# A cross-attention stage on one core: where the sums over turned probabilities stand among scores and turns, how many places hold turned probabilities, two buffers for results, and the pair loop written out

## The edit

- Every group's 36 sums are cut into two pieces of 18 (t from 0 to 6 and from 6 to 12), in all groups, and every piece stands between the scores and the turn; `behind` is gone. The last group of a sequence had its pieces behind the turns of steps 1 and 8 and in steps 2 and 9; it has them in steps 2 and 3, and 9 and 10.
- The projection of the pair before moves from step 3 to step 8 (to step 4 behind the last pair).
- Queries are asked in steps 1 (two), 5 and 7, where they were asked in 5, 7 and 10 (two).
- `prob_t` has five places, so that the units of a group lie side by side and in order; `keep_sums` is one copy for each group, where groups out of order took two.
- `on_t` becomes a list of two buffers, used by turns; the second is the memory of `g.xn`, which this stage does not read.
- All 16 pairs are written out on PE, DVE, ACT and POOL. SP's loop of loads stays.

```diff
-    su, total, R = nu // 2, nu * NP, 4
+    su, total, R = nu // 2, nu * NP, 5
...
-    place = (0, 1, 2, 3, 0, 1, 2, 3, 2, 0, 1, 2, 3, 1)
-    free_at = (-1, 0, 0, 0, 1, 1, 2, 2, 3, 3, 3, 4, 4, 5)
-
-    pieces = {4: (0, 0, 0, 0, 6, False), 5: (0, 0, 0, 6, 12, False), 6: (0, 0, 1, 0, 6, False),
-              7: (0, 0, 1, 6, 12, False), 8: (0, 0, 2, 0, 4, True), 9: (0, 0, 2, 4, 12, False),
-              11: (0, 1, 0, 0, 6, False), 12: (0, 1, 0, 6, 12, False), 13: (0, 1, 1, 0, 6, False),
-              0: (-1, 1, 1, 6, 12, False), 1: (-1, 1, 2, 0, 4, True), 2: (-1, 1, 2, 4, 12, False)}
-    ask_at = {5: (0,), 7: (1,), 10: (2, 3)}
+    place = (0, 1, 2, 3, 0, 1, 2, 3, 4, 0, 1, 2, 3, 4)
+    free_at = (-1, -1, 0, 0, 1, 1, 2, 2, 0, 3, 3, 3, 4, 4)
+
+    pieces = {4: (0, 0, 0, 0, 6), 5: (0, 0, 0, 6, 12), 6: (0, 0, 1, 0, 6), 7: (0, 0, 1, 6, 12),
+              9: (0, 0, 2, 0, 6), 10: (0, 0, 2, 6, 12), 11: (0, 1, 0, 0, 6), 12: (0, 1, 0, 6, 12),
+              13: (0, 1, 1, 0, 6), 0: (-1, 1, 1, 6, 12), 2: (-1, 1, 2, 0, 6), 3: (-1, 1, 2, 6, 12)}
+    ask_at, tail = {1: (0, 1), 5: (2,), 7: (3,)}, 4
...
-            with eng.Fori(0, NP // 2 - 1) as j:
-                for b in range(2):
-                    for u in range(nu):
-                        step(2 * j + b + 1, u, 1 - b)
-            for u in range(nu):
-                step(NP - 1, u, 1)
-            for u in range(4):
+            for i in range(1, NP):
+                for u in range(nu):
+                    step(i, u, i % 2)
+            for u in range(tail + 1):
                 step(NP, u, 0)
...
+        def projects(i, u):
+
+            return u == (tail if isinstance(i, int) and i == NP else 8) and among(i - 1, NP)
...
                 if live(i, u, 0):
                     scores(i, u, b)
-                if ready and not behind:
-                    sums(i + d, h, x, first, last)
-                if u == 3 and among(i - 1, NP):
-                    project(i - 1)
+                if u in pieces:
+                    d, h, x, first, last = pieces[u]
+                    if among(i + d, NP):
+                        sums(i + d, h, x, first, last)
+                if projects(i, u):
+                    project(i - 1, 1 - b)
...
-                if ready and behind:
-                    sums(i + d, h, x, first, last)
```

More of the change, by code:

```diff
@@ L902, in attend_heads @@
         bank_den, den = st.sb("bank_den", [P, 2, BANKS]), st.sb("den", [P, 2])
-        on_t = st.sb("on_t", [C, 2, width])
+        on_t = [st.sb("on_t", [C, 2, width]), g.xn[0:C, :, :].rearrange("p t d -> p (t d)").rearrange(
+            "p (b w) -> p b w", b=2)]
         ps_s = st.ps("ps_s", [P, BANKS, 512])
@@ L1025, in queries @@
                     pe.wait_ge(q_kept, n)
-                if q == 0 and up(i - 1):
-                    pe.wait_ge(out_kept, i - 1)
+                if q == 0 and up(i - 2):
+                    pe.wait_ge(out_kept, i - 2)
                 for h in range(hq):
@@ L1066, in sums @@
                 units = members[x]
-                at = min(place[su * h + m] for m in units)
+                at = place[su * h + units[0]]
                 out = ps_o[0:C, 0:len(units) * P].rearrange("p (m r) -> p m r", r=P)
@@ L1082, in sums, with project @@
                     m.then_inc(summed, 1)
-            def project(i):
+            def project(i, b):
                 pe.wait_ge(o_kept, 6 * (i + 1))
-                pe.wait_ge(q_kept, nq * (i + 2))
+                pe.wait_ge(q_kept, nq * (min(i + 3, NP + 1) if isinstance(i, int) else i + 3))
                 for h in range(heads):
-                    m = pe.matmul(ps_q[:, 0:PAIR], vo[0:C, h, :], on_t[:, :, h * L:(h + 1) * L],
+                    m = pe.matmul(ps_q[:, 0:PAIR], vo[0:C, h, :], on_t[b][:, :, h * L:(h + 1) * L],
                                   start=(h == 0), stop=(h == heads - 1))
@@ L1093, in step @@
             def step(i, u, b):
-                d, h, x, first, last, behind = pieces.get(u, (0, 0, 0, 0, 0, None))
-                ready = behind is not None and among(i + d, NP)
                 if live(i, u, 0):
                     scores(i, u, b)
-                if ready and not behind:
-                    sums(i + d, h, x, first, last)
-                if u == 3 and among(i - 1, NP):
-                    project(i - 1)
+                if u in pieces:
[4 more added lines that the diff above has]
+                    project(i - 1, 1 - b)
                 asks = ask_at.get(u, ()) if live(i, u, 0) else ()
@@ L1196, in high_part, with keep_sums @@
                                    ps_t[k][0:NK, :].rearrange("p (t r) -> p t r", t=GT), ACT.Copy).then_inc(high, 1)
-            def keep_sums(i, h, x):
+            def keep_sums(i, h, x, b):
                 n = 2 * i + h
                 act.wait_ge(summed, 3 * n + x + 1)
[L1202 to L1216, removed]
+                if h == 0 and x == 0 and up(i - 1):
+                    act.wait_ge(projected, i - 1)
+                m, k = members[x][0], len(members[x])
+                act.activation(on_t[b][:, h, m * P:(m + k) * P], ps_o[0:C, 0:k * P], ACT.Copy).then_inc(o_kept, 1)
             def out(i):
@@ L1225, in step @@
                     exps(i, u)
[L1226 to L1229, removed]
+                if u in pieces:
+                    d, h, x, _, last = pieces[u]
+                    if last == KT and among(i + d, NP):
+                        keep_sums(i + d, h, x, b if d == 0 else 1 - b)
+                if projects(i, u):
                     out(i - 1)
```

## What the kernel has to compute

```python
q = (x @ Wq).reshape(B, N, HEADS, DIM_HEAD).transpose(0, 2, 1, 3)
k = (context @ Wk).reshape(B, M, HEADS, DIM_HEAD).transpose(0, 2, 1, 3)
v = (context @ Wv).reshape(B, M, HEADS, DIM_HEAD).transpose(0, 2, 1, 3)
dots = jnp.einsum('bhnd,bhmd->bhnm', q, k) * SCALE
attn = jax.nn.softmax(dots, axis=-1)
out = jnp.einsum('bhnm,bhmd->bhnd', attn, v)
out = out.transpose(0, 2, 1, 3).reshape(B, N, inner)
return out @ Wo + bo
```

## Baseline

| | before |
|---|---|
| median of 3 runs (lowest to highest) | 4950.19 us (4949.07 to 4953.28) |
| the profiled execution: its own time | 4950.27 us |
| its span, first to last instruction | 4948.2 us |
| mean granted TensorE clock, share of full speed | 0.903 |
| busy: PE, PEld, DVE, ACT, POOL | 85%, 70%, 68%, 52%, 43% |
| this stage's first score and its last projection | 1321.7 us, 2874.9 us |

### Profiler output for the unedited kernel

One profiled execution on the slowest core, in us unless ns is written; L12 is line 12 of the kernel. 1 busy time (PEld: TensorE's weight loads), 2 busy tenths in 40 slices (PEclk: granted clock), 3 DMA queues, 4 the chain that ended last, 5 costly groups with the idle time before them and its releaser, 6 DMA issues. The chain is left out here.

```text
span 4948.2 us, 97541 instructions
## 1 busy us (share of the span) xinstructions
PE 4203.3 (85%) x31863; PEld 3482.7 (70%) x31863; DVE 3358.1 (68%) x6433; ACT 2556.5 (52%) x5682; POOL 2126.0 (43%) x2167
## 2 busy tenths in 40 slices
PE   5499999994699999999999967788799999959684
PEld 4277777773588888888888855566577777747573
DVE  4477777766566666667667678887677777755545
ACT  0066666652255555555555546666366666634341
POOL 0122222221466666667667646676122222214320
PEclk6599999996799999999999988888799999979796
DMA  7354454520110000001010010000445454410371
GB/s 254 88 116 102 109 111 100 115 62 10 34 29 25 25 25 24 25 25 29 20 30 25 15 35 18 17 1 0 93 107 113 103 113 110 97 45 0 86 183 40
DMA packets 102712, 316.74 MB, mean 64 GB/s; under 512 B 36390, under 2 KB 44888, under 8 KB 102424
## 3 DMA queue, kind: packets, MB, share of 16 engines
q1 hardware_dynamic: 98840, 294.71, 25.2%
q10 hardware_dynamic: 3584, 18.43, 1.0%
HBM read 146.07 MB, written 19.54 MB: 33 GB/s over the span
## 5 line engine op out<-in xcount | busy, mean ns | idle before, releaser
L998 POOL TENSOR_TENSOR a1m_prob<-a1m_prob,a1m_den 128x500 f32<-128x500 f32 x672 | 667.1, 1020 | 480.3 <-DVE a1m_den L1158 480.3
L1184 ACT ACTIVATE a1m_prob<-a1m_ps_s,a1m_neg_max 128x500 f32<-128x500 f32 x672 | 447.5, 675 | 663.7 <-DVE a1m_neg_max L1137 663.7
L1134 DVE TENSOR_REDUCE a1m_bank_max<-a1m_ps_s 128x1 f32<-128x500 f32 x672 | 452.1, 678 | 358.8 <-PE a1m_ps_s L1046 356.1
L715 DVE TENSOR_REDUCE a0m_bank_max<-a0m_ps_s 112x1 f32<-112x500 f32 x768 | 489.2, 669 | 153.3 <-PE a0m_ps_s L579 148.9
L715 DVE TENSOR_REDUCE a2m_bank_max<-a2m_ps_s 112x1 f32<-112x500 f32 x768 | 489.2, 669 | 148.8 <-PE a2m_ps_s L579 144.3
L1079 PE MATMUL a1m_ps_o<-a1m_prob_t,a1m_cn 125*96 125x256 f32 (+1 forms) x3456 | 539.7, 312 | 0.4 <-DVE a1m_prob_t L1146 0.4
L1079 PEld LDWEIGHTS a1m_ps_o<-a1m_prob_t,a1m_cn 125*96 125x96 f32 x3456 | 497.6, 171 | 35.2 <-issue 0.6
L1046 PE MATMUL a1m_ps_s<-a1m_cxt,a1m_qhi 96*128 96x500 f32 x1344 | 439.4, 409 | 28.8 <-issue 24.6
L798 ACT ACTIVATE a0m_prob_t<-a0m_ring 125x448 f32<-125x448 f32 x768 | 391.3, 545 | 97.1 <-PE a0m_ring L533 93.2
L798 ACT ACTIVATE a2m_prob_t<-a2m_ring 125x448 f32<-125x448 f32 x768 | 391.2, 545 | 95.2 <-PE a2m_ring L533 92.2
L1059 PE MATMUL a1m_ps_t<-g_ident,a1m_prob 128*125 128x128 f32 x2688 | 376.5, 287 | 69.4 <-DVE a1m_prob_t L1146 69.4
(11 more groups left out here) (768 smaller groups left out, 9107.8 us busy)
## 6 DMA issues: line engine op xcount, KB each, us to landing
a0m_ks<-a0m_k_hi SPq DMA_DIRECT2D x256, 187.5 KB
a2m_ks<-a2m_k_hi SPq DMA_DIRECT2D x256, 187.5 KB
a0m_ks<-a0m_k_lo SPq DMA_DIRECT2D x128, 187.5 KB
a2m_ks<-a2m_k_lo SPq DMA_DIRECT2D x128, 187.5 KB
ctx_t<-cprep_tr ACTq DMA_DIRECT2D x32, 562.5 KB
a0m_raw<-ctx_t SPq DMA_DIRECT2D x32, 562.5 KB
a1m_cxt<-ctx_t SPq DMA_DIRECT2D x32, 562.5 KB
a2m_raw<-ctx_t SPq DMA_DIRECT2D x32, 562.5 KB
```

What stands on the lines that cost most here:

```text
L715: dve.tensor_reduce(bank_max[:, h % 2, u, c:c + 1], ps_s[0:ur, c, 0:BK], AX.X, ALU.max).then_inc(maxed, 1)
L998: pool.tensor_tensor(prob[:, s, at], prob[:, s, at], den[:, s:s + 1].broadcast_to([P, BK]), ALU.mult).then_inc(divided, 1)
L1134: dve.tensor_reduce(bank_max[:, s, k:k + 1], ps_s[:, k, 0:BK], AX.X, ALU.max).then_inc(bank_maxed, 1)
L1184: act.activation(prob[:, s, k * BK:(k + 1) * BK], ps_s[:, k, 0:BK], ACT.Exp, bias=neg_max[:, s:s + 1], accum_out=bank_den[:, s, k:k + 1]). ...
```

## On the chip

Change in run time: -3.2%.

The changed kernel takes 4795.76 us (median of 4 runs, 4792.43 to 4798.91); the kernel before, in the same comparison, 4951.73 us (4 runs, 4949.07 to 4956.55). The ratio is 0.9684, with a 95% interval of 0.9667 to 0.9701.

What follows compares the result with a forecast made beforehand. TensorE's own order was taken to bound the later pairs. Order 75.5, jumps 44.6 and slow clock 32.7 sum to 152.8 us off 4950.27: forecast 4798 us, range 4788 to 4832.

Steps and rivals of the forecast that it cites:

- The bound: In the 15 later pairs TensorE, busy 93%, sets the end; only its idle time and slow clock can be won.
- The order, 75.5 us: Moved sums, projection and queries shorten each later pair from 91.32 to 86.29 us, 75.5 us over 15 pairs.
- Six jumps, 44.6 us: Writing out all pairs removes the loop's six jumps back, 7.44 us each, 44.6 us together.
- The slow clock, 32.7 us: Half clock after the waits in old steps 1 and 8, 22 pieces by 1.49 us, goes: 32.7 us gained.
- First pair and rest: First pair gains waits in step 1, loses work from steps 8 to 10: put at nothing, 4 us either way.
- The slow clock stays: Rival, chance 0.17: half clock remains, 4820 us if each step 1 is hit, 4830 if the cause lies elsewhere.
- The waits reappear: Rival, chance 0.07: with shorter steps GpSimd or VectorE becomes late, the 75.5 us are not won, 4874 us.
- The code arrives too late: Rival, chance 0.04: instruction packets for the written-out code stop TensorE, 329 us if each of 87 does, 5127 us.

Runs made afterwards that it cites:

- e4: Changed kernel with step 1 filled too: the second group's sums cut into three pieces, the last in step 1, first query moved to step 0; 4763.98 us.
- e1: Changed kernel with the loop over two pairs put back on PE, DVE, ACT and POOL; 4842.26 us, ratio to the kernel before 0.9785.
- e2: Kernel before with all pairs written out and nothing else changed; 4897.77 us, ratio 0.9902.
- e3: Changed kernel with the projection in step 9 instead of step 8; 4837.74 us, and 4840.47 us when the same kernel ran once more (e3_again).
- e5: The kernel of e4 with the projection in step 9 instead of step 8; 4811.54 us, ratio 0.9727.

## Afterwards

### Why the prediction was right, point by point

**The bound.** TensorE's own order set the end. Shown by e4: with the last waits covered, the stretch is TensorE's busy time, with turns in it that still drag by some 0.4 us.

**The order, 75.5 us.** Pairs are 86.40 us long, forecast 86.29; 15 times 91.32 - 86.40 is 73.8 us. The form of each step was right. Two sizes were a little off. A step with a piece of 18 takes 6.48 us, not 6.41. The piece itself takes 1863.34 - 1860.21 = 3.13 us from start to start, as forecast (3.14). What was short are the scores ahead of it: the price was read in old step 2, whose scores stand behind sums and take 1911.78 - 1909.74 = 2.04 us, while those of the new step 2 stand behind a query and take 1860.21 - 1858.10 = 2.11. That is 0.07 us in four steps. Step 8 with the projection came out at 6.93 as forecast. Step 1 takes 7.70 instead of 7.86; that price was read in a looped pair, and e1 and e2 show that the loop made the difference.

**Six jumps, 44.6 us.** By e1 43.3, and the six of the kernel before are 43.8. By the stage the loop is worth 46.4 us in the new order (e1 against after) and 51.5 in the old one (before against e2), with what the looped step 1 or 10 adds and, in the old order, three struck turns. The price of 7.44 us from one jump was good; what the loop does to steps that are not at its ends was missed, 0.2 us a pair.

**The slow clock, 32.7 us.** All of it is gone: the stretch's clock reads 1.00. The 32.7 us were what the sum of the steps left over; read one by one, the 22 struck steps of the kernel before lie 34.0 us above the clean ones. With 43.8 for the jumps that leaves 73.1 of the 150.9 us for the order, where the lengths of the pairs give 73.8. By e2 the struck turns stay when the loop alone goes, by e1 they go when the order alone changes: the order removed them, as said.

**First pair and rest.** Put at nothing with 4 us either way; the first pair is 1.3 us shorter, its step 1 longer (9.54 instead of 5.82 us) and its step 8 shorter (6.24 instead of 9.18). With the program outside the stage varying by up to 16 us between executions, that the median is met within 2.2 us is partly luck. The forecast is borne out by the stage: 150.9 us of the 152.8 that were summed for it.

**The rivals.** *The slow clock stays* fell in this kernel: the parted wait of step 1 was struck in none of 15 pairs. But its doubt, that step 10 was spared by luck of timing, was a fair one for the bare turns, as e3 shows. On the page "TensorE: Matmul & The Clock Gate" of the Trainium skill, the section "Why this matters for your kernels", which was set against the rows, names only longer gaps as costly in mid-kernel. The trace disagrees: half clock behind gaps of some 1.65 us, 53 times in the table above, and in the later pairs of e2 no wait is longer than 1.7 us. *The waits reappear* fell: two kinds of wait are left, both foreseen. *The code arrives too late* fell: no "issue" wait in the later pairs of after or of e2. The larger instruction queue of after, which answers to the earlier trace rows, brought 71 packets, fewer than with the loop:

```profile
q8 instruction: 71, 1.16, 0.4%
```

**What stays open.** Whether a bare turn is struck is not decided by the wait alone. The two rows of e3 have the same wait, the same work behind it and about the same DMA share at either clock, so none of these decides by itself. The strict sequence in e5 speaks for when the wait falls rather than for chance. The bare turns of e2 follow one as well: of every four pairs, step 1 is struck in the first two and step 8 in the last three. In e3 the pairs that aren't struck are all 88.6 to 88.7 us long, so that the wait comes back at one rhythm. But e3's pairs differ from e5's, of 86.6 to 88.2 us, not in length alone: e3 has a second, parted wait ahead in each pair. Which of the two makes 1 of 15 into 10 of 15 was not separated; the chip doesn't, since e3_again ran on that of e5. Also not tried: the new order with a single result buffer, in which the projection at step 8 and the copy of step 5 would wait for each other, and with four places.

### What to carry to other kernels

Where one engine sets the end and waits for a reply, put independent work of its own that fills the wait ahead of the waiting instruction: the same matmuls, only moved, took away the idle time and with it the half clock that followed. Carry on until that engine has no wait left in its stretch; the last one was worth 31 us here (e4). And price a loop's jump on that engine from its row: 7 us each here, where straight code flowed past with no wait that the profile lists.

### What the runs showed of the hardware that was not expected

- The same 1.65 us of idle TensorE is followed by half clock in 19 of 30 cases (e2), 10 of 15 (e5) or 1 of 15 (e3, twice), at 1.2 to 1.6 us each. Two waits of 2.0 to 2.2 us in sum with a turn of 1.87 us between them never were, in 90 cases.
- This loop costs more than its jumps: in a looped pair of e1 ScalarE's first exponential starts 0.32 us behind VectorE's maxima, in a written-out one of after 0.19, and VectorE's denominator, which waits for the exponentials, 2.44 instead of 2.31. That reaches TensorE where it waits for what follows: 0.2 us in step 1 of every looped pair.
- Some 1300 us of straight code on four engines brought fewer instruction packets on the larger queue (71) than the loop with its seven passes (87), and no wait of TensorE for them.
